# A hand-scheduled decoder layer: the planner of its instruction order gets new durations and a new rule for consecutive gathers

### What is the reference?

```
x = x + self_attention(layernorm(x))            # 16 heads of 16, causal
x = x + cross_attention(layernorm(x), ctx)      # ctx 375 rows per batch, key mask
x = x + moe(layernorm(x))                       # 8 experts, top 2
```

### Which lines change?

The diff touches only `Plan` and its tables. `opens` no longer adds `LANDS` between two DMAs of the same kind on the same engine: the second can start when the first has left the engine. `LANDS` itself grows for the two gathers. Some durations in `COST` are replaced, all of `BIAS` and `SLACK` as well. No instruction is added, removed or changed; buffers and semaphores are as before. Every engine gets another order.

```diff
 COST = {
-    "T": {"pb": (0.1, 0.26), "idx": (0.45, 0.54), "sta": (0.12, 0.28), 
+    "T": {"pb": (0.1, 0.26), "idx": (0.48, 0.68), "sta": (0.19, 0.28), 
...
-        "cb": (0.86, 1.03), "cnt": (0.45, 0.62), "combine0": (0.54, 0.7), "combine1": (0.92, 1.1),
...
+        "cb": (0.86, 1.03), "cnt": (0.2, 0.36), "combine0": (0.54, 0.7), "combine1": (0.99, 1.06),
...
     "A": {
...
-        "cross_q": (0.43, 0.54), "dec": (0.53, 0.66), "dre": (0.36, 0.47), "e": (1.32, 1.43),
-        "es": (0.31, 0.42), "cpc": (0.43, 0.54), "exc": (0.37, 0.48), "exps": (0.43, 0.54), "fT": (0.25, 0.36),
+        "cross_q": (0.43, 0.54), "dec": (0.53, 0.66), "dre": (0.36, 0.47), "e": (1.33, 1.36),
+        "es": (0.31, 0.42), "cpc": (0.42, 0.54), "exc": (0.5, 0.61), "exps": (0.43, 0.54), "fT": (0.25, 0.36),
...
 BIAS = {
...
-          "place3": 120, "q2m": -1555, "q2s": 1165, "qk": -1585, "rwa": -39, "si": 177, "slots": -550, "split": 166,
...
-    "A": {"cross_q": -1253, "dre": -701, "e": 665, "es": 240, "exc": 2134, "exps": 228, "fT": -779, "fs": 189,
...
-    "P": {"W": 282, "bq": 108, "fold": 223, "gk": 391, "gx": -65, "mkb": -348, "qTf": 141, "qg": 13, "qgf": 151,
-          "scatter": 267, "set": -355, "stats0": -52, "stats1": 124, "stats2": -45, "xn0": -71, "xn1": 792},
...
+          "pd": 1033, "pick": 37, "place1": -207, "place2": -55, "q1": 2051, "q2m": -4000, "q2s": 168, "qk": 497,
...
+    "A": {"cpc": -2604, "cross_q": -2112, "dec": -435, "dre": -494, "e": 2588, "es": -936, "exc": -141, "exps": 546,
...
+    "P": {"W": 230, "bq": -209, "foldq": 457, "gk": 281, "gx": 363, "mkb": -3, "qTf": 840, "qg": -19, "qgf": 26,
+          "scatter": -240, "set": -72, "stats0": 525, "stats1": -4, "stats2": -2823, "xn0": 319, "xn1": -936},
...
-SLACK = {"T": 0.18, "V": 0.04, "A": 0.0, "P": 0.33, "S": 0.0}
+SLACK = {"T": 0.11, "V": 0.0, "A": 0.1, "P": 1.27, "S": 0.0}
...
-    LANDS = {"later": 8.0, "zero": 8.0, "gx": 2.6, "gk": 3.2, "scatter": 3.0, "kd": 2.5, "ldmask": 4.0, "ldctx": 3.0, "ldctxT": 4.0}
+    LANDS = {"later": 8.0, "zero": 8.0, "gx": 3.2, "gk": 3.3, "scatter": 3.0, "kd": 2.5, "ldmask": 4.0, "ldctx": 3.0, "ldctxT": 4.0}
...
             for d in parts[k][2]:
-                if d[0] == eng and d[1][0] not in self.LANDS:
+                if d[0] == eng and (d[1][0] not in self.LANDS or d[1][0] == stage[0]):
                     t = max(t, self.end[d] if eng in "VA" else self.begin[d] + parts[d][0][0])
                 else:
                     lag = self.LANDS.get(d[1][0]) if d[1][0] in self.LANDS else self.LAG.get(d[0] + eng, 0.15)
```

More of the change, by code:

```diff
@@ L53 @@
 COST = {
[1 row of a table removed]
[1 row of a table added]
         "G": (0.43, 0.6), "R": (0.87, 1.03), "Sc": (0.74, 0.9), "Ss": (0.98, 1.15), "at": (0.49, 0.65),
[2 rows of a table removed]
[2 rows of a table added]
         "kTx": (0.19, 0.36), "kp": (1.77, 1.95), "logits": (0.9, 1.06),
[1 row of a table removed]
[1 row of a table added]
         "okx1": (1.19, 1.35), "onT0": (0.19, 0.35), "onT1": (0.2, 0.38), "oproj0": (0.87, 1.03),
[1 row of a table removed]
[1 row of a table added]
         "pvc": (0.66, 0.79), "pvs": (0.43, 0.59), "pvx": (0.89, 1.03), "qTx": (0.76, 0.92),
         "qgT": (0.19, 0.36), "qk": (1.79, 1.95), "regs": (0.6, 0.6), "siT": (0.19, 0.36),
-        "tpc": (0.4, 0.56), "sts": (0.98, 1.14), "stx": (0.89, 1.07), "tm": (0.48, 0.65),
[2 rows of a table removed]
+        "tpc": (0.43, 0.62), "sts": (0.98, 1.14), "stx": (0.89, 1.07), "tm": (0.48, 0.65),
[2 rows of a table added]
         "am": (0.53, 0.62), "combine0": (0.34, 0.42), "combine1": (0.6, 0.69), "consts": (0.5, 0.58),
         "cum": (0.17, 0.25), "drn": (0.33, 0.42), "fin": (0.34, 0.42), "fn": (0.4, 0.48), "hz": (0.6, 0.69),
[1 row of a table removed]
[1 row of a table added]
         "maxs": (0.3, 0.38), "mb": (0.08, 0.17), "nrm0": (0.69, 0.78),
[1 row of a table removed]
[1 row of a table added]
         "oproj0": (0.34, 0.42), "oproj1": (0.34, 0.42), "pick": (0.52, 0.62), "q1": (0.34, 0.42),
[1 row of a table removed]
[1 row of a table added]
         "rwa": (0.07, 0.16), "rwb": (0.5, 0.59), "si": (0.33, 0.42), "stats0": (0.54, 0.62),
         "stats1": (0.56, 0.64), "stats2": (0.56, 0.64), "tb0": (0.09, 0.17),
[1 row of a table removed]
[1 row of a table added]
         "tb5": (0.17, 0.25), "tm": (0.53, 0.62), "top": (1.03, 1.11), "v": (0.33, 0.42),
@@ L96 @@
 BIAS = {
[L97 to L101, removed]
[9 rows of a table removed]
-          "kTx": -233, "late": 222, "oTc": -519, "oTs": -56, "onT0": -543, "onT1": 3727, "q": 2621, "qTx": 38,
[3 rows of a table removed]
-    "S": {"kd": -716, "later": -295, "ldctx": 70, "ldctxT": -381, "ldmask": -428},
+    "T": {"G": -2893, "R": 18, "Sc": -1465, "Ss": -2340, "at": -920, "cb": 3384, "cnt": -1281, "combine0": 2729,
+          "combine1": 2212, "cross_q": -97, "fT": -198, "fo": 3089, "idx": 314, "inf": 3060, "kTx": 42, "logits": 9,
+          "mTs": 217, "nrm0": 2, "nrm1": -789, "okx0": -124, "okx1": -1313, "onT0": -721, "onT1": -1124,
+          "oproj0": 58, "oproj1": 395, "ovx0": -29, "ovx1": 402, "pkf": -158, "pvc": -2222, "pvs": -700, "pvx": 75,
+          "qTx": 939, "qgT": -261, "qk": 176, "regs": -727, "siT": 778, "sta": -738, "sts": -3884, "stx": -122,
[5 rows of a table added]
+          "rwa": 285, "rwb": -858, "si": 173, "slots": -741, "split": -24, "stats0": -101, "stats1": 231,
+          "stats2": -378, "tb0": 475, "tb1": -340, "tb2": -839, "tb3": 2438, "tb4": -989, "tb5": 855, "tm": 22,
+          "top": -679, "v": 320, "xn0": -128, "xn1": 83, "y": -1320},
+    "A": {"cpc": -2604, "cross_q": -2112, "dec": -435, "dre": -494, "e": 2588, "es": -936, "exc": -141, "exps": 546,
+          "fT": 7, "fs": -479, "kTx": -851, "late": 53, "oTc": -838, "oTs": -103, "onT0": 320, "onT1": -770,
+          "ones": 129, "qTx": -101, "qe": -46, "qgT": -1227, "qx": 232, "rwe": 19, "siT": 558, "sig": -223,
[3 rows of a table added]
+    "S": {"kd": 466, "later": -103, "ldctx": 118, "ldctxT": 113, "ldmask": 142, "out": -937, "zero": -146},
 }
-SLACK = {"T": 0.18, "V": 0.04, "A": 0.0, "P": 0.33, "S": 0.0}
+SLACK = {"T": 0.11, "V": 0.0, "A": 0.1, "P": 1.27, "S": 0.0}
 def kind(stage):
@@ L134 @@
 ENDS = {"S": "row", "st": "row", "at": "half", "tm": "half", "pv": "column"}
-SWITCH, SHUN = 0.09, 0
+SWITCH, SHUN = 0.09, 0.0
 def modes(stage):
```

### What does the profiler show before the change?

The page is one execution under the profiler, slowest core; times in us unless marked ns, Lnnn a source line. Parts: engine busy times, 40 slices in busy tenths (PEclk is TensorE's granted clock), DMA queues, the critical chain, the costliest instruction groups (busy, mean ns, idle before and its releaser), DMA issues.

```text
span 440.4 us, 11549 instructions
## 1 busy us (share of the span) xinstructions
PE 410.2 (93%) x4027; PEld 308.1 (70%) x4027; DVE 292.8 (66%) x965; ACT 287.8 (65%) x782; POOL 154.6 (35%) x214
## 2 busy tenths in 40 slices
PE   7989999999979989999998699988999999999996
PEld 5766687777757667776676446655567788898984
DVE  4656857558683885568774684479755758787653
ACT  4123758768577586896997257766767666666562
POOL 4403503011360380307104389428704233434220
PEclk9999999999988999999998689999999999999999
DMA  7985607565233321121001033433643312212201
GB/s 204 168 244 180 217 3 226 183 154 183 91 108 112 109 58 42 37 76 62 22 2 43 25 103 143 144 121 136 209 114 120 128 43 63 65 50 57 66 10 55
DMA packets 21191, 45.95 MB, mean 104 GB/s; under 512 B 2664, under 2 KB 12104, under 8 KB 21136
## 3 DMA queue, kind: packets, MB, share of 16 engines
q1 hardware_dynamic: 17680, 33.90, 25.5%
q0 software_dynamic: 3056, 10.10, 8.5%
q10 hardware_dynamic: 400, 1.22, 0.9%
HBM read 26.86 MB, written 18.35 MB: 103 GB/s over the span
## 4 chain that ended last, share of the span: by engine, by line
PE 59%; DVE 13%; ACT 13%; issue 6%; DMA 4%; POOL 2%; SPq 1%; another core or an unknown queue 1%; DVEq 0%; ACTq 0%; POOLq 0%
PE ps L817 47%; PE ps L820 13%; ACT sc L1580 5%; ACT pT L1588 3%; DMA kv<-kd_d,idk 2%; DMA xbo<-in_x 2%; DVE sc L1252 1%; DVE mxz L1257 1%; ACT pT L1574 1%; DVE tcm L1457 1%; DVE st L1180 1%; DMA kd_d<-kd 1%; DVE drn L1531 1%; DVE wc L1468 1%; DVE mc L1458 1%
## 5 line engine op out<-in xcount | busy, mean ns | idle before, releaser
L1580 ACT ACTIVATE sc<-sc,nm 112x375 f32<-112x375 f32 x128 | 73.9, 611 | 8.2 <-DVE nm L1252 6.7
L1252 DVE CUSTOM_DVE_ANT_0 sc<-ps,mkb 112x375 f32<-112x375 f32 x128 | 64.5, 544 | 18.9 <-PE ps L817 18.5
L817 PE MATMUL ps<-wm,xsT 128*128 x168 | 61.9, 502 | 2.5 <-ACT xsT L1638 1.9
L820 PE MATMUL ps<-cst,sc 112*125 112x112 f32 x384 | 56.8, 290 | 4.0 <-DVE nm L1252 2.5
L820 PEld LDWEIGHTS ps<-cst,sc 112*125 112x125 f32 x384 | 49.0, 195 | 13.5 <-DVE nm L1252 4.7
L1588 ACT ACTIVATE pT<-ps 125x448 f32<-125x448 f32 x96 | 50.6, 550 | 3.7 <-PE ps L820 3.7
L817 PEld LDWEIGHTS ps<-wm,xsT 128*128 128x128 f32 x168 | 29.9, 192 | 22.0 <-issue 19.8
L1257 DVE TENSOR_REDUCE mxz<-ps 112x2 f32<-112x224 f32 x64 | 21.6, 386 | 20.1 <-PE ps L817 20.1
L1574 ACT ACTIVATE pT<-ps 112x448 f32<-112x448 f32 x32 | 16.6, 543 | 27.5 <-PE ps L817 27.5
L817 PE MATMUL ps<-cxT,cqT 32*112 32x375 f32 x256 | 29.1, 526 | 1.4 <-ACT pT L1574 0.4
L1686 ACT ACTIVATE okb<-okb,sm 112x64 f32<-112x64 f32 x64 | 21.4, 344 | 8.9 <-DVE sm L1486 8.9
(11 more groups left out here) (241 smaller groups left out, 991.7 us busy)
## 6 DMA issues: line engine op xcount, KB each, us to landing
kd_d<-kd SPq DMA_DIRECT2D x21, 384.0 KB
xs_d<-xs SPq DMA_DIRECT2D x8, 896.0 KB, 5.4
wm<-in_wmoe SPq DMA_DIRECT2D x8, 768.0 KB, 4.9
cxp<-in_ctx SPq DMA_DIRECT2D x8, 420.4 KB
cxT<-in_ctxT SPq DMA_DIRECT2D x32, 93.8 KB, 3.6
mki<-in_mask SPq DMA_DIRECT2D x8, 164.1 KB, 6.4
out<-xbo SPq DMA_DIRECT2D x8, 112.0 KB, 1.9
cst<-in_consts ACTq DMA_DIRECT2D x1, 634.0 KB, 11.5
```

The costliest lines, as they stand in the source:

```text
L817: return e.matmul(o, l, r, start=start, stop=stop)
L820: return e.transpose(o, i, ident[0:n, 0:n])
L1252: e.tensor_tensor_reduce(sc[:, m % RS, j, :], ps[0:S, bk, 0:NK], mkb[:, b % 2, :], 1.0, 3e38, ALU.add, ALU.min, nm[:, m % RS, j:j + 1]).th ...
L1580: e.activation(sc[:, n % RS, j, :], sc[:, n % RS, j, :], ACT.Exp, bias=nm[:, n % RS, j:j + 1], scale=-1.0).then_inc(a_ex, 1)
```

### How long did it take before?

| | |
|---|---|
| runs shown | 440.98, 446.49, 640.25 us; median 446.49 |
| profiled execution | 442.19 us, of which the span from first to last instruction 440.40 |
| mean granted clock of TensorE in the span | 0.977 of full speed |
| busy in the span: PE, DVE, ACT, POOL | 410.2, 292.8, 287.8, 154.6 us |
| instructions | 11549 |
| DMA | 45.95 MB, mean 104 GB/s |

### What happened to the run time?

The edit saved 0.95% of the run time.

The changed kernel takes 438.23 us (median of 20 runs) where the kernel before, run beside it, takes 442.48 (20 runs). The ratio is **0.9905, interval 0.9878 to 0.9931**: a gain of about 1%, real but inside the 2% band. The profiled execution fell from 442.19 to 438.97 us, its span from 440.4 to 437.2.

What follows compares the result with a forecast made beforehand. PE was taken to bound the kernel, busy 410.2 of 440.4 us. The terms -3.2 - 2.8 - 2.3 + 2.3 = -6.0 took 442.2 to 436.2, forecast 436 us, own range 431 to 441, full range 424 to 448.

Steps and rivals of the forecast that it cites:

- within 2%: Whole kernel: the time stays between 433.4 and 451.0 us, no change a measurement can tell; chance 0.52.
- Part 1: List stretch before the first tiles: gathers following each other let tiles 1 and 2 come some 7 us sooner; -3.2 us.
- the part's second test: Between the last cross-attention units and the first tiles: PE idle under 2 us.
- the lower bound: List stretch: gain zero, since tile 0 comes no sooner and PE's order may again put the list wait ahead.
- Part 2: Four POOL weight folds at 125.89 that stretch a DVE multiply: half the 5.6 us cost goes; -2.8 us.
- its test: Around the folds: no DVE operation at L1308 over 1 us and no half clock.
- the waits only change places: Folds catch DVE again, and the list wait stays ahead of the tiles; 442 us, chance 0.22.
- Part 3: Tile stage, 287 to 321 us: about half of PE's 4.7 us idle goes; -2.3 us, test idle under 2.5 us.
- Part 4: Everything else: new biases, slack and durations deal all steps again, bounds -4.6 and +4.6; counted as a loss, +2.3 us.
- All three holes close: List stretch, fold burst and tile stage all gain in full, -16.8 us, to 425 us; chance 0.22.
- A gather blocks POOL ahead of the router: POOL's in-order queue: a waiting gather or W holds batch 7's statistics or scatter, delaying the last list; 453 us, chance 0.14.
- the two tests that the forecast set itself: Whole kernel: wrong if PE idles 30 us or more, or its busy time moves beyond what the clock explains.

Runs made afterwards that it cites:

- Run 2: The changed kernel with POOL's gathers, statistics, scatters and W comparisons, from gather 0 on, in the old kernel's sequence (gathers apart): 444.69 us, ratio 1.0058.
- Run 6: The kernel before with gathers 1 and 2 moved on POOL directly behind gather 0: 443.54 us, ratio 1.0026.
- run 5: The kernel before with an added wait that holds each weight fold to the scores of its planned unit: 438.39 us, ratio 0.9917.
- run 3: The changed kernel with an added wait that holds each weight fold to the scores of its planned unit: 431.04 us, ratio 0.9738.
- run 8: The changed kernel with folds held, scatter pairs apart, and keys-and-values gather 1 moved ahead of row gather 19 on POOL: 423.97 us, ratio 0.9587.
- run 11: The kernel of run 8 with the product reading keys-and-values gather 1, and two ScalarE steps, moved behind tile 18's transposes: 422.46 us, ratio 0.9549.
- run 4: The changed kernel with the second scatter pair of each run of four scatters moved behind the next POOL steps: 432.63 us, ratio 0.9764.
- run 7: The changed kernel with both edits, folds held (run 3) and scatter pairs apart (run 4): 426.03 us, ratio 0.9623.
- run 9: The kernel before with POOL alone in the new sequence from gather 0 up to comparison W 3: 446.78 us, ratio 1.009.
- run 10: The kernel before with block 3's scatter pair moved directly behind block 2's, so four scatters run in a row: 445.73 us, ratio 1.0102.

### Why was the prediction right, and where it was not?

The forecast of 436 us and the case "within 2%" came true, but by terms that cancel in another way than forecast: two of the four missed, one hid two large terms, and the place of the largest saving, PE's busy time, was held to stay. That the sum came so close is luck in good part.

**Part 1 (-3.2) came out near its size, but not by its step.** On its ground, the list stretch, idle time and clock cost fall from 6.1 to 3.3 us, by 2.8. The step "tiles 1 and 2 can therefore be gathered some 7 us sooner" failed for tile 1: gather 1 was to follow within 2 us and came 5.8 us later, again behind the statistics and now a scatter too. POOL, 245 to 255 us:

```profile
245.21 1.00 POOL L1802 DMA_INDIRECT xs<-xs_d,idg  x1 [2.59 <-DMA xs_d<-y,idu]
247.64 0.96 POOL L1786 DMA_INDIRECT xs_d<-y,idu  x1 [1.44 <-DVE idu L1340]
...
250.97 1.03 POOL L1802 DMA_INDIRECT xs<-xs_d,idg  x1 [0.19 <-issue]
252.31 0.96 POOL L1802 DMA_INDIRECT xs<-xs_d,idg  x1 [0.30 <-issue]
```

Sooner came gathers 2 to 4 (the last goes out at 254.83 instead of 262.40), and the list: DVE has it at 247.0 instead of 249.7, and the 2.14 us that PE waited for it are gone. PE, 247 to 250 us:

```profile
247.50 0.26 PE L818 MATMUL ps<-lst,cst 56*56 56x1 f32 x2
248.32 0.44 PE L821 MATMUL ps<-cst,xs 128*128 128x128 f32 x2 [0.55 <-DVE xbo L1278]
249.44 0.47 PE L818 MATMUL ps<-oh,cst 56*128 56x2 f32 x4 [0.68 <-DVE oh L1358]
249.84 4.45 PE L818 MATMUL ps<-wm,xsT 128*128 x8
```

So the part's second test, PE idle under 2 us ahead of the first tiles, was met. Run 2 shows that this stretch needs the gathers in a run (4.1 us longer without). Run 6 does the step alone, in the old order, and it is worth nothing (-0.2% to 0.7%): PE still waits for the list there, as the lower bound had it.

**Part 2 (-2.8) did not come.** The collision was priced rightly in kind (run 5 gains 3.7 us where 5.6 was counted), but it did not go; one like it came elsewhere, with another victim. L1308 (L1309 in the changed kernel) stayed at 0.43 us or less, as its test asked, but the half clock around the folds is there. By the rows the new collision costs 5.9 us (2.77 idle and half of 6.36), so the term is +0.4; by the runs it is about +3.7 (7.4 in run 3 less 3.7 in run 5), good to about 3 us. The rival "the waits only change places" was right here, for the reason it gave: nothing in the planner models it. The prediction held the planned distance of the folds for the real one; the program had no wait that kept it. The Trainium skill, page "SBUF — State Buffer", section "SBUF: two separate sides", lets a VectorE operation that needs the shared port and a GpSimd one exclude each other for one whole instruction. The trace goes beyond that for back-to-back instructions: 4.14 us over four folds of 0.9. With the folds apart (run 3) the rule fits: no `y` over 0.61 us, and the longest of the others, L1305, takes 1.00 beside one fold of 0.91.

**Part 3 (-2.3) did not come either.** From the last list to the last tile PE's idle time falls by only 1.1 us, to 3.8 where the test asked for under 2.5, and a half-clock piece of 5.65 us busy is new there, about 2.8 us: +1.7 in all. The waits for ACT's copy, on which the term was built, did go (2.8 us in the whole kernel before, 0.4 after). In their place PE stands 1.92 us at 306.6 and 1.25 at 311.0, in the first steps of the recurrence, which the part had not looked at. Runs 8 and 11 show for the longer gap that it waits for the gather of keys and values; run 11 has 1.55 us of idle time and no half clock between last list and last tile, 3.4 less than before.

**Part 4 (+2.3) hid two large terms.** The new scatter run costs 6.2 us (run 4). Against that the attention is better dealt: with the stalls out on both sides its end moves from 243.2 (run 5) to 235.1 us (run 7), of which some 3 us are one half-clock piece that run 5 has ahead of this point and run 7 behind it. Up to the last `fo` these and part 2 cancel to 0.2 us. Behind the last tile PE idles 1.6 us less.

**The rivals.** "All three holes close" did not happen; that its 425 us is about what the new order takes without the two stalls (run 7, 426) is chance. "The waits only change places" was right for the folds and wrong for the list. "A gather blocks POOL ahead of the router" did not happen in the change; run 9 shows that the mechanism is real, at 4.23 us of PE. Of the two tests that the forecast set itself, PE idle under 30 us was met with 27.7. The other, that PE's busy time moves by no more than the clock explains, was not: the clock explains 3.7 us more, and it fell by 0.7.

### What carries over to other kernels?

An order planned on modelled times holds only what the program waits for: where the plan spaces steps of an engine that runs ahead, write the wait or expect a burst. Before crediting a planner's rule, move the one step by hand in the old order; a transfer that comes sooner is worth nothing while the consumer's queue has something late ahead of it. And read a 1% result stage by stage: here a gain of some 3% (run 7 against run 5, both with the folds held) lay under one stall that had moved and one that was new, each visible as a short idle of TensorE with a half-clock piece behind it.

### What did the hardware show that was not expected?

- TensorE's signals, normally recorded 0.01 to 0.05 us after the matmul ends, came up to 1.2 us late beside a pair of indirect scatters and up to 4.02 us late beside four in a row (3.96 at the same place in run 3, 1.8 and 1.9 at two others); those held back arrive together. ScalarE's row then names no engine as releaser.
- Three VectorE operations on SBUF that started just ahead of or within a run of GpSimd folds ended 0.15 to 0.27 us behind the run: 3.26 and 4.14 us under four folds and 1.87 under three, for operations that otherwise take about 0.42. Not every such operation is held: the `xn` that started 0.06 us ahead of a fold in the kernel before (117.59) took its usual 0.41.
- Short idles go with the lower clock level, but their length alone does not decide it. The long half-clock pieces of the changed kernel come with PE gaps of 1.9 to 3.0 us (2.77 at 156.5, 3.02 at 212.7, 1.92 at 306.6), and run 11, whose longest gap after the start is 0.94 us, has 0.996 of full clock. But in runs 9 and 10 a gap of 2.48 us at 128.7 is followed by full clock (1.00 from 131.2 to 160), and in run 7 a piece of 6.8 us at half clock (235.8 to 242.6) follows gaps of at most 0.94.
